# Reordering the token-wise pass of a hybrid block: light expert one tile further ahead, two roots in one GpSimd operation

## Chip, core and metric

The kernel runs on one core of a Trainium2 chip. The metric is the device time in microseconds of one execution of the whole program; lower is better. The core has five instruction queues: TensorE (PE; its weight loads are shown as PEld), VectorE (DVE), ScalarE (ACT), GpSimd (POOL) and SyncE (SP), which here issues the transfers. They meet only through semaphores.

## What is computed

The program is attention block a, feed-forward, attention block b, feed-forward, on 32 sequences of 512 tokens with 256 features. The part that the change touches runs twice, once behind each attention block, token by token. Cut to what matters:

```python
# feed-forward, called on layernorm(x); x = x + light_out + heavy_out
def rms_norm(x, gamma):
    norm = jnp.maximum(jnp.linalg.norm(x, axis=-1, keepdims=True), 1e-12)
    return x / norm * x.shape[-1] ** 0.5 * gamma
def feed_forward(x, gamma, w1, b1, w2, b2):
    h = jax.nn.gelu(rms_norm(x, gamma) @ w1 + b1, approximate=False)
    return h @ w2 + b2
light_out = feed_forward(x, light_gamma, light_w1, light_b1, light_w2, light_b2)   # 256 -> 128 -> 256
s = jnp.einsum('bnd,d->bn', x, routing_token)      # picks 256 tokens a sequence for the heavy expert
...
# ahead of the first pass: y = cell_out @ W_out, x = x + y, where cell_out = Sq * silu(Sq)
```

The layernorm has no gain, so its result and the rms norm of that result both follow from one mean and one variance a token: std, 1/sqrt(var + eps) and their product give one scale and one shift.

## The kernel before

`light_phase` is called twice: as pass "la" (`first` is true: it also forms cell_out, multiplies by W_out and adds x) and as pass "lb". A tile n is one sequence: 512 tokens as 4 groups of 128 partitions, 256 features each; NB = 32 tiles a pass. A tile goes through these functions, each written on the engine that runs it (x1 is the tile behind the first residual, xr the normalised tile):

- SP: `load_cell`, `load_x` (four buffers xt), `store_x2`, `store_xr`.
- ACT `silu_parts` (tanh and square of the cell's output, two buffers ot, one th, one osq), DVE `silu_square` (their combination oo), PE `turn_o` (8 transposes into PSUM tile pa), ACT `put_o` (copy oT), PE `output_layer` (16 matmuls into pb). These only in pass la.
- DVE `normalise`: x1 = x + pb (la only), bn_stats and bn_aggr on the four groups (tile mv), then a wait for POOL, which takes two powers with an addition between them (lines 861, 862, 865), then five small operations that end in rscale and shift.
- ACT `scale_x` (four activations, xr), PE `turn_x` (8 transposes into the same pa), ACT `put_x` (xrT), PE `hidden` (into pc), ACT `gelu`, PE `light` (bias rows L901, second layer L905, into pd), DVE `residual` (xo = x1 + pd), and DVE `score` (dot product with the routing token).

The order of each queue is written out by hand: `steps` runs `step(m, b)` with n = 4m + b for all queues alike, first for j from -2, then a loop, then the tail. What step n does is which functions stand in `step`, in which order, and for which tile: n - 1, n, n + 1 or n + 2. Every `wait` is for a semaphore that counts tiles; pa, pb, pc, pd, th, osq, oo, oT, xrT, mv, rscale and shift exist once, so a later tile also waits for the reader of the earlier one.

Of the kernel before, what the change touches and what calls it, by code (L numbers as in the profile page):

```python
# [16 lines left out]
P = 128  # L17
NB = 32
# [679 lines left out]
def light_phase(nc, tag, xin, cell, W_out, gamma, w1, b1, w2, b2, token, x2, xr_rows, s_rows):  # L698
# [6 lines left out]
    with ExitStack() as ctx:  # L705
# [25 lines left out]
        std = sb("std", [P, 4])  # L731
        veps = sb("veps", [P, 4])
        halves = sb("halves", [P, 2, 4])
        rstd = sb("rstd", [P, 4])
# [24 lines left out]
        st_done, ag_done, ve, r1, r2, r3, r4, r5, scale_done, xr_done = map(  # L759
            sem, ("st", "ag", "ve", "r1", "r2", "r3", "r4", "r5", "r6", "xr"))  # L760
# [16 lines left out]
        def steps(eng, step):  # L777

            for j in range(-2, 4):
                step(j // 4, j % 4)  # L780
            with eng.Fori(1, NB // 4 - 1) as m:
                for b in range(4):
                    step(m, b)
            for j in range(NB - 4, NB + 1):
                step(j // 4, j % 4)

        @block.sync
        def _(sp):
# [37 lines left out]
            def step(m, b):  # L826
                if valid(m, b + 2):
                    load_x(m + (b + 2) // 4, (b + 2) % 4)
                if first and valid(m, b + 3):
                    load_cell(m + (b + 3) // 4, (b + 3) % 4)  # L830
                if valid(m, b - 1):
                    store_x2(m + (b - 1) // 4, (b - 1) % 4)
                if valid(m, b):
                    store_xr(m, b)
# [13 lines left out]
        def _(pool):  # L848
# [6 lines left out]
            def step(m, b):  # L855
                n = m * 4 + b
                if valid(m, b):
                    pool.wait_ge(ag_done, n * 4 + 4)
                    wait(pool, scale_done, n * 2)
                    pool.sem_inc(passed, 1)  # L860
                    nc.gpsimd.tensor_tensor(std[:], mv[:, :, 1], halves[:, 0], ALU.pow).then_inc(r2, 1)
                    nc.gpsimd.tensor_scalar(veps[:], mv[:, :, 1], LN_EPS, None, ALU.add).then_inc(ve, 1)
                    pool.wait_ge(ve, n + 1)
                    pool.sem_inc(passed, 1)
                    nc.gpsimd.tensor_tensor(rstd[:], veps[:], halves[:, 1], ALU.pow).then_inc(r1, 1)
# [4 lines left out]
        def _(pe):  # L870
# [55 lines left out]
            def step(m, b):  # L926
                n = m * 4 + b
                if valid(m, b - 1):
                    hidden(n - 1)
                if first and valid(m, b + 1):  # L930
                    turn_o(n + 1)
                if valid(m, b - 1):
                    light(n - 1)
                if first and valid(m, b + 1):
                    output_layer(n + 1)
                if valid(m, b):
                    turn_x(n, b % 2, n + 2 if valid(m, b + 1) else NB)
# [9 lines left out]
        def _(dve):  # L947
# [28 lines left out]
            def normalise(n, e, f, uses):  # L976
# [8 lines left out]
                wait(dve, xr_done, n * 4)  # L985
# [4 lines left out]
                dve.wait_ge(r1, n + 1)  # L990
                dve.wait_ge(r2, n + 1)
                nc.vector.tensor_tensor(norm[:], std[:], rstd[:], ALU.mult).then_inc(r3, 1)
# [6 lines left out]
                nc.vector.scalar_tensor_tensor(rscale[:], inv[:], 16.0, rstd[:], ALU.mult, ALU.mult).then_inc(scale_done, 1)  # L999
# [17 lines left out]
            def step(m, b):  # L1017
                n = m * 4 + b
                if first and valid(m, b + 1):
                    silu_square(n + 1)  # L1020
                if valid(m, b):
                    normalise(n, b % 2, b, m)
                if valid(m, b - 1):
                    score(n - 1, (b - 1) % 2)
# [7 lines left out]
        def _(act):  # L1032
# [33 lines left out]
            def step(m, b):  # L1066
                n = m * 4 + b
                if valid(m, b - 1):
                    put_x(n - 1)
                if first and valid(m, b + 1):  # L1070
                    put_o(n + 1)
                if valid(m, b - 1):
                    gelu(n - 1)
                if first and valid(m, b + 2):
                    silu_parts(n + 2, b % 2, m * 2 + (b + 2) // 2)
                if valid(m, b):
                    scale_x(n, b % 2, b, m * 2 + b // 2)
# [896 lines left out]
```

## Time and profile before

| | us |
|---|---|
| median of 3 runs | 8092.14 (8088.13 to 8095.13) |
| the profiled execution, device time | 8094.66 |
| its span in the trace | 8092.9 |
| pass la, first to last turn of an xr tile | 3557.0 to 3934.3 |
| pass lb, first to last turn of an xr tile | 7023.4 to 7311.6 |

The profile is of one execution. Its page gives 6982.8 us of busy TensorE, 4681.5 of VectorE, 3792.0 of ScalarE and 2981.4 of GpSimd in the whole span; most of that lies in stages that the change does not touch (the recurrent scan, attention). The two passes are read by stretch. The timeline lists instructions in order of time and merges neighbours of one kind; the number in brackets is how long the engine had been idle before, and the arrow names the instruction that released it. A merged duration reaches to the end of the last one, which overlaps the start of the next instruction on a pipelined engine.

### The profile page before, as it was taken

How to read it: one execution, taken by the hardware profiler on the slowest of the kernel's cores; microseconds unless marked ns; L12 is line 12 of the kernel's file. 1: busy time of each engine (PE TensorE's matmuls, PEld its weight loads, DVE VectorE, ACT ScalarE, POOL GpSimd, SP SyncE). 2: the span in 40 equal slices, each digit the busy share in tenths (PEclk: the TensorE clock that was granted, in tenths of full speed). 3: DMA queues.
4: the chain of work that ended last, by engine and by line, in shares of the span. 5: the costliest groups of instructions: out<-in, count | busy, mean ns of one | idle time of the engine just before them, and what ended most of it. 6: DMA issues, size and time to landing. Idle time of an engine off the chain costs nothing. (4 is left out here: it accounts for less than half of the span.)

```text
span 8092.9 us, 160088 instructions
## 1 busy us (share of the span) xinstructions
PE 6982.8 (86%) x56680; PEld 3882.0 (48%) x56680; DVE 4681.5 (58%) x7514; ACT 3792.0 (47%) x5940; POOL 2981.4 (37%) x2952
## 2 busy tenths in 40 slices
PE   6777599999999999978369978899999999771899
PEld 3444255555555555545256645333333333340766
DVE  4666466666666666656441146677777777555211
ACT  3444355555555555545401134466666666533011
POOL 0000477777777777721003400122222222220143
PEclk9999799999999999989759999899999999885699
DMA  8666623322432232235201146433333333350111
GB/s 106 140 142 144 102 43 56 46 43 43 57 45 43 43 59 43 31 97 173 72 23 51 56 128 206 136 87 81 85 86 83 85 84 86 89 171 27 36 56 44
DMA packets 1263315, 653.12 MB, mean 81 GB/s; under 512 B 665302, under 2 KB 1244380, under 8 KB 1261404
## 3 DMA queue, kind: packets, MB, share of 16 engines
q1 hardware_dynamic: 1244508, 597.32, 33.3%
q0 software_dynamic: 18432, 50.36, 2.0%
q8 instruction: 290, 4.75, 0.3%
q14 instruction: 85, 0.70, 0.0%
HBM read 360.37 MB, written 285.54 MB: 80 GB/s over the span
## 5 line engine op out<-in xcount | busy, mean ns | idle before, releaser
L304 DVE TENSOR_TENSOR acc<-acc,state 128x1024 f32<-128x1024 f32 x1024 | 1262.6, 1233 | 501.5 <-PE acc L222 501.5
L319 ACT ACTIVATE state<-acc 128x1024 f32<-128x1024 f32 x1024 | 1048.8, 1024 | 1013.0 <-PE acc L250 1000.8
L1854 DVE TENSOR_REDUCE atmx<-atqp 128x2 f32<-128x1024 f32 x1024 | 1252.6, 1224 | 403.7 <-PE atqp L1773 350.0
L1908 ACT ACTIVATE atal<-atkp 128x512 f32<-128x512 f32 x2048 | 1114.1, 599 | 681.0 <-PE atkp L1782 679.7
L250 PE MATMUL acc<-dm,kr 64*128 64x256 f32 x8192 | 1129.4, 391 | 0.3 <-DVE dm L306 0.2
L193 POOL TENSOR_SCALAR kz<-kbuf,negq 128x512 f32<-128x512 f32 x256 | 655.9, 2562 | 642.5 <-PE acc L250 619.3
L250 PEld LDWEIGHTS acc<-dm,kr 64*128 64x128 f32 x8192 | 786.0, 187 | 68.9 <-issue 1.6
L199 POOL TENSOR_SCALAR kr<-krow,rowaq 128x512 f32<-128x512 f32 x512 | 792.4, 1589 | 0.0
L1752 POOL TENSOR_SCALAR_AFFINE_SELECT atlow<-atal 128x512 f32<-128x512 f32 x512 | 326.2, 637 | 1210.9 <-ACT atal L1908 1210.9
L1782 PE MATMUL atkp<-atqk 99*128 99x512 bf16 x2048 | 692.5, 387 | 53.6 <-DMA atqk<-atrow 3.9
L306 DVE TENSOR_TENSOR dm<-ret,colm 128x256 f32<-128x256 f32 x1024 | 435.3, 425 | 412.6 <-PE ret L232 412.6
L1773 PE MATMUL atqp<-atqk 96*128 96x512 bf16 x2048 | 619.6, 384 | 25.3 <-DMA atqk<-qk_dram 20.7
L240 PE MATMUL sq<-state,qz 128*32 128x256 f32 x8192 | 624.8, 380 | 3.2 <-issue 3.1
L232 PE MATMUL ret<-state,kz 128*32 128x256 f32 x8192 | 624.0, 381 | 0.0
L222 PE MATMUL acc<-rows,spread_b 64*128 64x512 bf16 x2048 | 401.7, 389 | 153.3 <-POOL kr L199 79.6
L195 POOL TENSOR_SCALAR qz<-qbuf,headq 128x512 f32<-128x512 f32 x256 | 525.9, 2054 | 0.0
L323 ACT COPY qo<-sq 128x256 f32<-128x256 f32 x1026 | 382.2, 373 | 193.7 <-PE sq L240 96.2
L222 PEld LDWEIGHTS acc<-rows,spread_b 64*128 64x128 bf16 x2048 | 98.6, 93 | 644.6 <-ACT state L319 514.1
L1794 PE MATMUL atpo<-atal,atone 128*32 128x512 f32 (+3 forms) x4096 | 381.8, 445 | 1.2 <-ACT atal L1908 1.0
L1782 PEld LDWEIGHTS atkp<-atqk 99*128 99x128 bf16 x2048 | 156.4, 96 | 467.5 <-ACT atal L1908 356.7
L240 PEld LDWEIGHTS sq<-state,qz 128*32 128x32 f32 x8192 | 248.1, 111 | 203.8 <-issue 9.3
L165 POOL MEMSET headq<- 128x4 f32 x1 | 0.1, 102 | 888.2 <-POOLq L32 888.2
(333 smaller groups left out, 10236.9 us busy)
## 6 DMA issues: line engine op xcount, KB each, us to landing
qk_dram<-prparts SPq DMA_DIRECT2D x384, 128.0 KB
atqk<-qk_dram SPq DMA_DIRECT2D x256, 192.0 KB, 3.0
atqk<-qk_dram SPq DMA_DIRECT2D x256, 128.0 KB, 2.8
v_rows_dram<-parts SPq DMA_DIRECT2D x32, 768.0 KB, 4.2
b_rows_dram<-parts SPq DMA_DIRECT2D x32, 768.0 KB, 6.7
rows<-v_rows_dram SPq DMA_DIRECT2D x64, 384.0 KB
rows<-b_rows_dram SPq DMA_DIRECT2D x128, 192.0 KB
xt<-in_L_attn_a_x_dram SPq DMA_DIRECT2D x32, 512.0 KB, 7.2
```

The costliest lines, as they stand in the source:

```text
L193: nc.gpsimd.tensor_scalar(kz[:, e, :, :, q::4], kbuf[:, r, :, at].rearrange("p (g c) t -> p t g c", c=8), negq[:, q:q + 1], None, ALU.mult ...
L195: nc.gpsimd.tensor_scalar(qz[:, e, :, :, 8 * q:8 * q + 8], qbuf[:, r, :, at].rearrange("p (g c) t -> p t g c", c=8), headq[:, q:q + 1], No ...
L199: nc.gpsimd.tensor_scalar(kr[:, e, :, :, a, 32 * q:32 * q + 32], krow[:, r, at], rowaq[:, a, q:q + 1], None, ALU.mult).then_inc(expanded, 1)
L232: mm = nc.tensor.matmul(ret[32 * z:32 * z + 32, u, 0:256], kz[:, e, k, 4 * u + z], state[:, par, u, 256 * z:256 * z + 256], start=False, s ...
L240: mm = nc.tensor.matmul(sq[32 * z:32 * z + 32, u, 0:256], weights(4 * u + z), state[:, par, u, 256 * z:256 * z + 256], start=True, stop=Tr ...
L250: mm = nc.tensor.matmul(acc[:, u, 256 * z:256 * z + 256], kr[64 * w:64 * w + 64, e, k, u, a], dm[64 * w:64 * w + 64, u], start=False, stop ...
L304: nc.vector.tensor_tensor(acc[:, u], acc[:, u], state[:, par, u], ALU.mult).then_inc(scaled_ready[u], 1)
L319: nc.scalar.activation(state[:, 1 - par, u], acc[:, u], ACT.Tanh).then_inc(state_ready[u], 1)
L1773: mm = nc.tensor.matmul(qp[:, c % 2, s], qk[0:R3, r, 0, h, qb * P:qb * P + P], qk[0:R3, r, 1, h, :], start=True, stop=True)
L1782: nc.tensor.matmul(kp[:, w % 2], qk[0:R3 + 3, r, 1, h, kb * P:kb * P + P], qk[0:R3 + 3, r, 0, h, :], start=True, stop=True).then_inc(k_don ...
L1854: nc.vector.tensor_reduce(mx[:, e, 0, 2 * c:2 * c + 2], qp[:, c % 2], AX_X, ALU.max, negate=True).then_inc(mx_done, 1)
L1908: nc.scalar.activation(al[:, s, h], kp[:, w % 2], ACT.Exp).then_inc(ex_done, 1)
```

## The change

In all queues, `steps` starts one tile earlier (j from -3). What stands in step n:

- PE: turn_x(n), light(n-1), turn_o(n+2), hidden(n), output_layer(n+2). Before: hidden(n-1), turn_o(n+1), light(n-1), output_layer(n+1), turn_x(n).
- DVE: statistics(n+1), score(n), scales(n+1), silu_square(n+3), residual(n-1). `normalise` is cut in two: `statistics` ends with two new small operations that write the variance, clipped at 0, and the variance plus eps into one tile `variance`; `scales` has the five small operations.
- POOL: one power over 8 elements a partition (variance to 0.5 and variance plus eps to -0.5 into `roots`), in place of two powers over 4 with an addition between them; for tile n+1.
- ACT: silu_parts(n+3), put_x(n), put_o(n+2), gelu(n), scale_x(n+1).
- SP: load_x(n+2), load_cell(n+4), store_x2(n-1), store_xr(n+1).

```diff
-        std = sb("std", [P, 4])
-        veps = sb("veps", [P, 4])
+        variance = sb("variance", [P, 2, 4])
         halves = sb("halves", [P, 2, 4])
-        rstd = sb("rstd", [P, 4])
+        roots = sb("roots", [P, 2, 4])
...
-            for j in range(-2, 4):
+            for j in range(-3, 4):
...
-                if first and valid(m, b + 3):
-                    load_cell(m + (b + 3) // 4, (b + 3) % 4)
+                if first and valid(m, b + 4):
+                    load_cell(m + 1, b)
...
-                if valid(m, b):
-                    store_xr(m, b)
+                if valid(m, b + 1):
+                    store_xr(m + (b + 1) // 4, (b + 1) % 4)
...
             def step(m, b):
                 n = m * 4 + b
-                if valid(m, b):
-                    pool.wait_ge(ag_done, n * 4 + 4)
-                    wait(pool, scale_done, n * 2)
+                if valid(m, b + 1):
+                    pool.wait_ge(var_done, n * 2 + 4)
+                    wait(pool, scale_done, n * 2 + 2)
                     pool.sem_inc(passed, 1)
-                    nc.gpsimd.tensor_tensor(std[:], mv[:, :, 1], halves[:, 0], ALU.pow).then_inc(r2, 1)
-                    nc.gpsimd.tensor_scalar(veps[:], mv[:, :, 1], LN_EPS, None, ALU.add).then_inc(ve, 1)
-                    pool.wait_ge(ve, n + 1)
-                    pool.sem_inc(passed, 1)
-                    nc.gpsimd.tensor_tensor(rstd[:], veps[:], halves[:, 1], ALU.pow).then_inc(r1, 1)
+                    nc.gpsimd.tensor_tensor(roots[:], variance[:], halves[:], ALU.pow).then_inc(roots_done, 1)
 
...
             def step(m, b):
                 n = m * 4 + b
-                if valid(m, b - 1):
-                    hidden(n - 1)
-                if first and valid(m, b + 1):
-                    turn_o(n + 1)
+                if valid(m, b):
+                    turn_x(n, b % 2, n + 2 if valid(m, b + 1) else NB)
                 if valid(m, b - 1):
                     light(n - 1)
-                if first and valid(m, b + 1):
-                    output_layer(n + 1)
+                if first and valid(m, b + 2):
+                    turn_o(n + 2)
                 if valid(m, b):
-                    turn_x(n, b % 2, n + 2 if valid(m, b + 1) else NB)
+                    hidden(n)
+                if first and valid(m, b + 2):
+                    output_layer(n + 2)
...
-            def normalise(n, e, f, uses):
+            def statistics(n, f, uses):
...
                 dve.sem_inc(passed, 1)
                 for t in range(4):
                     nc.vector.bn_stats(stats[:, t], xt[:, f, t]).then_inc(st_done, 1)
-                wait(dve, xr_done, n * 4)
                 for t in range(4):
                     dve.wait_ge(st_done, n * 4 + t + 1)
                     dve.sem_inc(passed, 1)
                     nc.vector.bn_aggr(mv[:, t], stats[:, t]).then_inc(ag_done, 1)
-                dve.wait_ge(r1, n + 1)
-                dve.wait_ge(r2, n + 1)
-                nc.vector.tensor_tensor(norm[:], std[:], rstd[:], ALU.mult).then_inc(r3, 1)
+                dve.wait_ge(ag_done, n * 4 + 4)
+                wait(dve, roots_done, n)
+                nc.vector.tensor_scalar(variance[:, 0], mv[:, :, 1], 0.0, None, ALU.max).then_inc(var_done, 1)
+                nc.vector.tensor_scalar(variance[:, 1], mv[:, :, 1], LN_EPS, None, ALU.add).then_inc(var_done, 1)
+
+            def scales(n, e):
+                dve.wait_ge(roots_done, n + 1)
+                nc.vector.tensor_tensor(norm[:], roots[:, 0], roots[:, 1], ALU.mult).then_inc(r3, 1)
                 dve.wait_ge(r3, n + 1)
                 wait(dve, ss_done, n - 1)
                 nc.vector.tensor_scalar(normc[:, e], norm[:], 16.0, 1e-12, ALU.mult, ALU.max).then_inc(r4, 1)
                 dve.wait_ge(r4, n + 1)
                 nc.vector.reciprocal(inv[:], normc[:, e]).then_inc(r5, 1)
                 dve.wait_ge(r5, n + 1)
-                nc.vector.scalar_tensor_tensor(rscale[:], inv[:], 16.0, rstd[:], ALU.mult, ALU.mult).then_inc(scale_done, 1)
+                wait(dve, xr_done, n * 4)
+                nc.vector.scalar_tensor_tensor(rscale[:], inv[:], 16.0, roots[:, 1], ALU.mult, ALU.mult).then_inc(scale_done, 1)
                 dve.wait_ge(scale_done, n * 2 + 1)
                 nc.vector.scalar_tensor_tensor(shift[:], mv[:, :, 0], -1.0, rscale[:], ALU.mult, ALU.mult).then_inc(scale_done, 1)
 
...
                 n = m * 4 + b
-                if first and valid(m, b + 1):
-                    silu_square(n + 1)
+                ahead = b + 1
+                if valid(m, ahead):
+                    statistics(n + 1, ahead % 4, m + ahead // 4)
                 if valid(m, b):
-                    normalise(n, b % 2, b, m)
+                    score(n, b % 2)
+                if valid(m, ahead):
+                    scales(n + 1, ahead % 2)
+                if first and valid(m, b + 3):
+                    silu_square(n + 3)
                 if valid(m, b - 1):
-                    score(n - 1, (b - 1) % 2)
                     residual(n - 1, (b - 1) % 2, (b - 1) % 4, m * 2 + (b - 1) // 2)
...
             def step(m, b):
                 n = m * 4 + b
-                if valid(m, b - 1):
-                    put_x(n - 1)
-                if first and valid(m, b + 1):
-                    put_o(n + 1)
-                if valid(m, b - 1):
-                    gelu(n - 1)
+                if first and valid(m, b + 3):
+                    silu_parts(n + 3, (b + 3) % 2, m * 2 + (b + 3) // 2)
+                if valid(m, b):
+                    put_x(n)
                 if first and valid(m, b + 2):
-                    silu_parts(n + 2, b % 2, m * 2 + (b + 2) // 2)
+                    put_o(n + 2)
                 if valid(m, b):
-                    scale_x(n, b % 2, b, m * 2 + b // 2)
+                    gelu(n)
+                if valid(m, b + 1):
+                    scale_x(n + 1, (b + 1) % 2, (b + 1) % 4, m * 2 + (b + 1) // 2)
```

TensorE in pass la, one step of the loop, before (lapa, lapb, lapc, lapd are the PSUM tiles; "la" is the pass; oo the gated product, xr the normalised tile):

```order
L887 MATMUL lapc<-laxrT,law1g 128x512 x2
L891 REGISTER_ALU
L895 MATMUL lapa<-laident,laoo 128x128 x8
L901 MATMUL lapd<-lab2p,laones 128x512 x2
L905 MATMUL lapd<-law2s,lahid 128x256 x4
L913 MATMUL lapb<-lawo,laoT 128x256 x8
L917 ISA
L923 MATMUL lapa<-laident,laxr 128x128 x8
```

and in the changed kernel:

```order
L918 MATMUL lapa<-laident,laxr 128x128 x8
L896 MATMUL lapd<-lab2p,laones 128x512 x2
L900 MATMUL lapd<-law2s,lahid 128x256 x4
L886 REGISTER_ALU
L890 MATMUL lapa<-laident,laoo 128x128 x8
L882 MATMUL lapc<-laxrT,law1g 128x512 x2
L908 MATMUL lapb<-lawo,laoT 128x256 x8
L912 ISA
```

The turn of xr (before L923) now stands at the step's start, light (L896, L900) right behind it, and the hidden layer (L882) behind light and the turn of oo; in front of the hidden layer and of the output layer (L908) there is other work of TensorE where there was the other end of their own chain.

VectorE in pass la, the step ahead of the loop, before:

```order
L974 SCALAR_TENSOR_TENSOR laoo<-lath,laosq 128x1024
L980 TENSOR_TENSOR laxt<-laxt,lapb 128x1024
L984 BN_STATS lastats<-laxt 128x6 x4
L989 BN_AGGR lamv<-lastats 128x2 x4
L992 TENSOR_TENSOR lanorm<-lastd,larstd 128x4
L995 TENSOR_SCALAR lanormc<-lanorm 128x4
L997 RECIPROCAL lainv<-lanormc 128x4
L999 SCALAR_TENSOR_TENSOR larscale<-lainv,larstd 128x4
L1001 SCALAR_TENSOR_TENSOR lashift<-lamv,larscale 128x4
L1007 SCALAR_TENSOR_TENSOR laprod,ladot<-laxr,latok 128x256 x4
L1010 TENSOR_TENSOR lass<-ladot,lanormc 128x4
L1015 TENSOR_TENSOR laxo<-laxt,lapd 128x1024
```

and in the changed kernel:

```order
L983 BN_AGGR lamv<-lastats 128x2 x4
L986 TENSOR_SCALAR lavariance<-lamv 128x4
L987 TENSOR_SCALAR lavariance<-lamv 128x4
L1007 SCALAR_TENSOR_TENSOR laprod,ladot<-laxr,latok 128x256 x4
L1010 TENSOR_TENSOR lass<-ladot,lanormc 128x4
L991 TENSOR_TENSOR lanorm<-laroots 128x4
L994 TENSOR_SCALAR lanormc<-lanorm 128x4
L996 RECIPROCAL lainv<-lanormc 128x4
L999 SCALAR_TENSOR_TENSOR larscale<-lainv,laroots 128x4
L1001 SCALAR_TENSOR_TENSOR lashift<-lamv,larscale 128x4
L969 SCALAR_TENSOR_TENSOR laoo<-lath,laosq 128x1024
L1015 TENSOR_TENSOR laxo<-laxt,lapd 128x1024
```

The score (L1007, L1010) moved to between bn_aggr with its two new operations (L986, L987) and the five small ones (L991 to L1001) that read what GpSimd returns.

ScalarE in pass la, one step of the loop, before:

```order
L1049 COPY laxrT<-lapa 128x1024
L1042 REGISTER_ALU
L1044 COPY laoT<-lapa 128x1024
L1054 ACTIVATE lahid<-lapc,lab1c 128x512
L1038 ACTIVATE lath<-laot 128x1024
L1039 ACTIVATE laosq<-laot 128x1024
L1057 ISA
L1063 ACTIVATE laxr<-laxt,lashift,larscale 128x256 x4
```

and in the changed kernel:

```order
L1042 ACTIVATE lath<-laot 128x1024
L1043 ACTIVATE laosq<-laot 128x1024
L1053 COPY laxrT<-lapa 128x1024
L1048 COPY laoT<-lapa 128x1024
L1058 ACTIVATE lahid<-lapc,lab1c 128x512
L1061 ISA
L1067 ACTIVATE laxr<-laxt,lashift,larscale 128x256 x4
```

The two activations on the cell's output moved from behind the gelu (lahid) to the step's start; the four that make xr still stand last, right behind the gelu, now for tile n+1 with the gelu of tile n.

## Rows read from the trace of the kernel before

**Rows 1.** Busy time by stretch (us: PE, PEld, DVE, ACT, POOL; PEclk, DMA share, GB/s).

```profile
3600.00:3880.00 280.00, 225.53 (x1069) 165.46 (x1067) 180.32 (x584) 149.72 (x208) 51.76 (x70) 1.00 0.59 176
7060.00:7280.00 220.00, 165.73 (x526) 88.56 (x524) 126.03 (x552) 88.51 (x143) 52.38 (x70) 0.83 0.54 169
```

**Rows 2.** Turns of the normalised tile in both passes (ns min/median/max; first to last start).

```profile
L923 PE MATMUL lapa<-laident,laxr x256: 272/273/477, 3557.0 to 3934.3; 128*128 128x128 f32 x128
...
L923 PE MATMUL lbpa<-lbident,lbxr x256: 272/273/449, 7023.4 to 7311.6; 128*128 128x128 f32 x128
```

**Rows 3.** Waits, first pass 3600 to 3880 us (total us, times, longest).

```profile
PE lapc L887 <- ACT laxrT L1049: 27.4, 24, 1.3
...
PE lapd L905 <- ACT lahid L1054: 27.1, 23, 1.2
```

**Rows 4.** Timeline, first pass, TensorE, one tile (start us, us, line, [idle before]).

```profile
3710.18 1.98 PE L887 MATMUL lapc<-laxrT,law1g 128*128 128x512 f32 x4 [1.10 <-ACT laxrT L1049]
...
3712.01 1.04 PE L895 MATMUL lapa<-laident,laoo 128*128 128x128 f32 x8
...
3712.97 0.60 PE L901 MATMUL lapd<-lab2p,laones 3*128 3x512 bf16 x2
...
3714.73 1.99 PE L905 MATMUL lapd<-law2s,lahid 128*128 128x256 f32 x8 [1.16 <-ACT lahid L1054]
...
3716.56 3.62 PE L913 MATMUL lapb<-lawo,laoT 128*128 128x256 f32 x16
...
3720.02 1.04 PE L923 MATMUL lapa<-laident,laxr 128*128 128x128 f32 x8
```

**Rows 5.** Timeline, first pass: VectorE and GpSimd.

```profile
3712.66 0.23 POOL L862 TENSOR_SCALAR laveps<-lamv 128x4 f32<-128x4 f32 x1
...
3713.07 1.03 POOL L865 TENSOR_TENSOR larstd<-laveps,lahalves 128x4 f32<-128x4 f32 x1 [0.18 <-POOL laveps L862]
...
3714.14 0.16 DVE L992 TENSOR_TENSOR lanorm<-lastd,larstd 128x4 f32<-128x4 f32 x1 [2.72 <-POOL larstd L865]
...
3715.03 0.43 DVE L1007 SCALAR_TENSOR_TENSOR laprod<-laxr,latok 128x256 f32<-128x256 f32 x1
...
3716.86 1.22 DVE L1015 TENSOR_TENSOR laxo<-laxt,lapd 128x1024 f32<-128x1024 f32 x1
...
3718.00 1.22 DVE L974 SCALAR_TENSOR_TENSOR laoo<-lath,laosq 128x1024 f32<-128x1024 f32 x1
...
3720.29 1.22 DVE L980 TENSOR_TENSOR laxt<-laxt,lapb 128x1024 f32<-128x1024 f32 x1 [1.07 <-PE lapb L913]
...
3722.99 0.41 DVE L989 BATCH_NORM_AGGREGATE lamv<-lastats 128x2 f32<-128x6 f32 x4
...
3723.65 1.01 POOL L861 TENSOR_TENSOR lastd<-lamv,lahalves 128x4 f32<-128x4 f32 x1 [9.55 <-DVE lamv L989]
```

**Rows 6.** Timeline, first pass: ScalarE.

```profile
3714.57 1.06 ACT L1038 ACTIVATE lath<-laot 128x1024 f32<-128x1024 f32 x1
...
3715.52 1.06 ACT L1039 ACTIVATE laosq<-laot 128x1024 f32<-128x1024 f32 x1
...
3721.09 1.01 ACT L1049 COPY laxrT<-lapa 128x1024 f32<-128x1024 f32 x1 [2.56 <-PE lapa L923]
```

**Rows 7.** Timeline, second pass: ScalarE and TensorE.

```profile
7150.84 0.69 ACT L1054 ACTIVATE lbhid<-lbpc,lbb1c 128x512 f32<-128x512 f32 x1 [2.08 <-PE lbpc L887]
...
7153.54 2.07 ACT L1063 ACTIVATE lbxr<-lbxt,lbshift,lbrscale 128x256 f32<-128x256 f32 x4 [2.02 <-DVE lbshift L1001]
...
7155.67 1.09 PE L923 MATMUL lbpa<-lbident,lbxr 128*128 128x128 f32 x8 [2.10 <-ACT lbxr L1063]
...
7157.86 3.42 PE L887 MATMUL lbpc<-lbxrT,lbw1g 128*128 128x512 f32 x4 [1.10 <-ACT lbxrT L1049]
```

**Rows 8.** Timeline, first pass: SyncE issues the store behind a residual.

```profile
3718.23 0.40 SPq L818 DMA_DIRECT2D x_dram<-laxo  x1
```

**Rows 9.** Stretch behind that issue (columns as in rows 1).

```profile
3726.20:3730.00 3.80, 3.29 (x15) 2.93 (x16) 3.53 (x16) 3.80 (x7) 0.00 (x0) 1.00 0.00 0
```

More of the change, by code:

```diff
@@ L758, in light_phase @@
             sem, ("th", "osq", "oo", "oturn", "oT", "y", "xplus"))
-        st_done, ag_done, ve, r1, r2, r3, r4, r5, scale_done, xr_done = map(
-            sem, ("st", "ag", "ve", "r1", "r2", "r3", "r4", "r5", "r6", "xr"))
+        st_done, ag_done, var_done, roots_done, r3, r4, r5, scale_done, xr_done = map(
+            sem, ("st", "ag", "var", "roots", "r3", "r4", "r5", "r6", "xr"))
         dot_done, ss_done, x_turned, xrT_done, h_done, gelu_done, light_done, x2_done = map(
```

## Prediction

> **What bounds the kernel now.** The change touches two passes, so I read them by stretch first [rows 1]: in pass la (3600 to 3880 us) TensorE is busy 225.53 of 280 us at full clock, no other engine above 180.32; in pass lb (7060 to 7280) it is busy 165.73 of 220 at a mean granted clock of 0.83, VectorE 126.03. The turns of the xr tile [rows 2] give the pace: 31 tiles from 3557.0 to 3934.3 are 12.17 us each in la, 31 from 7023.4 to 7311.6 are 9.30 in lb.
>
> Then the timeline of la, one tile on TensorE [rows 4]. From one hidden layer (3710.18) to the next (the turn at 3720.02 + 1.04 + 1.10 of waiting = 3722.16) is 11.98 us. Of that TensorE stands twice: 1.10 before the hidden layer, for the copy of the tile it has just turned, and about 1.16 before the second layer, for the gelu of the hidden layer that it has just made. The waits of the whole stretch say the same [rows 3]: 24 times 1.1 and 23 times 1.2. Start to start, the work itself is: hidden 1.83, turn of oo 0.96, second layer 1.83, output layer 3.46; the turn of xr has the same shape as that of oo, so 0.96; the two bias rows about 0.50 (0.60 with their overlap). Sum **9.54 us**. So la is bound by TensorE plus two round trips to ScalarE in its own order.
>
> In lb the same two round trips exist, and a third: TensorE waits 2.10 for xr, and ScalarE had itself waited 2.02 for VectorE's shift [rows 7], which stands behind two powers and an addition of GpSimd; in la VectorE waits 2.72 for those [rows 5]. There also the clock falls: the hidden layer at 7157.86 took 3.42 where the same four matmuls took 1.98 in la [rows 4, 7]. What came before it was a stop of 2.10, a turn of 1.09 and a stop of 1.10.
>
> **Part 1, order on TensorE in la.** Let t = 0 be the start of turn_x(n), where output_layer(n+1) has just ended. Now: turn_x(n) to 0.96, light(n-1) to 3.29, turn_o(n+2) to 4.25, hidden(n) to 6.08, output_layer(n+2) to 9.54. I test each wait for cover. The copy xrT takes 1.10 from the turn's end to the release; light gives 2.33. The copy oT needs the same 1.1; hidden gives 1.83. The gelu that light reads is a step old. Output_layer's pb is read by VectorE's addition, over by 1.4. What remains is turn_x(n+1), which needs xr(n+1), by two chains:
> - From y(n+1), ended at 0. Today from the output layer's end (3716.56 + 3.62 = 3720.18) to the end of bn_aggr (3722.99 + 0.41) are 3.22 us [rows 4, 5]. Two new operations 0.40 (the small ones follow each other by 0.18, 0.89 for five, and these come behind a wait), hand-over to GpSimd 0.25 (3723.40 to 3723.65), the power 1.8 (below), back 0.04, five small ones 0.89 (3714.14 to the next one at 3715.03), hand-over to ScalarE 0.25 like that to GpSimd, scale_x 2.07, 0.06 to TensorE (7155.61 to 7155.67 in lb [rows 7]): 9.0.
> - From hidden(n), whose end lies at 6.23 (1.98 with its overlap): 0.04, gelu 0.69, scale_x 2.07, 0.06 [rows 7]: 9.1.
> Both end before 9.54, by 0.5 and 0.4.
>
> **Part 2, VectorE's round in la.** 3.22, 0.40, the score 1.83 (3715.03 to 3716.86), a rest of the power 0.3, five small ones 0.89, oo 1.14 (the spacing of two such passes, 3716.86 to 3718.00) and the residual 1.22 [rows 5]: 9.0. The old wait for GpSimd, 2.72 in this tile, is now filled by the score. This round would be the next limit, 0.5 behind TensorE.
>
> **Part 3, the power.** No row shows one over 8 elements. Two over 4 took 1.01 and 1.03, the addition over 4 only 0.23 [rows 5]. Lower bound 1.0 (nothing per element), upper 2.05 (all per element). I take 1.8: the addition's 0.23 is near what any GpSimd operation costs, the other 0.8 looks like work on elements, and doubles. The score covers 1.83 of the 2.1 that the detour takes, so between the bounds VectorE waits 0 to 0.55; with TensorE 0.5 behind as the limit both cost nothing.
> The Trainium skill (GPSIMD Engine Reference, Performance versus the Vector engine) puts GpSimd's elementwise work at a fixed dispatch plus about 2.6 cycles an element; four more elements would then be an estimated 0.01 us and the power 1.0. The rows don't bear that out for a power as against an addition, and by it only VectorE's round would be shorter, 8.7, and the first rival below less likely.
>
> **Part 4, ScalarE and SyncE in la.** ScalarE per step: th and osq 1.06 each, two copies 1.01 each [rows 6], gelu 0.69, scale_x 2.07: 6.9 of 9.54. Its order matters: silu_parts(n+3) starts when scale_x(n) ends, at -0.4, and ends by 1.6; the copy of xr follows to 2.6, and turn_o needs it at 3.29. Slack 0.6. SyncE issues the stores when a residual has ended (3716.86 + 1.22 = 3718.08, store at 3718.23 [rows 5, 8]), then x, then the cell; from 3726.2 on nothing moves [rows 9]. So a cell lands 8.1 us behind the residual. Its reader stood a whole step later; now load_cell(n+4) goes out behind residual(n-2), at about 0, lands by 8.2, and silu_parts(n+4) wants it at 9.1. Covered, with 0.9. If it is late, silu_parts holds the copies queued behind it on ScalarE, and TensorE's turn_o waits for those.
> So la runs at 9.54: (11.98 - 9.54) x 31 = **-76 us**. Bounds: 9.3 (bias rows and gaps smaller), -83; and the first rival's 10.2.
>
> **Part 5, pass lb.** Without the oo work the ring through ScalarE decides: turn 0.96, light 2.33, hidden 1.98, 0.04, gelu 0.69 (0.1 of it overlaps the next), scale_x 2.07, 0.06: 8.0 us at full clock. VectorE: 9.0 less the addition and oo, under 7. GpSimd's chain is off the path. Against it stands the clock. TensorE's stops melt into one of 2.8 us (from hidden's end to the next turn), longer than the 2.10 ahead of the fall above, behind 5.3 of unbroken work. A fall then meets work with no slack. The low share of the time is now (1 - 0.83) x 2 = 34%. If it stays and always meets work, the tile takes 8.0 / (1 - 0.17) = 9.6; if the clock never falls, 8.0. I take 9.0, nearer the upper end, since the one stop is long, but there is one and not three: (9.30 - 9.0) x 31 = **-9 us**, bounds -40 and +10.
>
> **Part 6, the ends.** The last tile of a pass has light(30) between its turn and its hidden layer, 2.33 where 1.10 of waiting was: +1.2 a pass, **+2**. The start has the same chain as before.
>
> **Sum.** -76 - 9 + 2 = -83, against the profiled execution's 8094.66 (1.8 outside its span, 2.5 above the median of the runs): **8012 us**.
>
> **Rivals.** (a) *VectorE becomes the limit in la*: waits inside its longer row of dependent small operations, and a power of 2.05, put 1.2 on its 9.0. Then 10.2 a tile, -55 - 9 + 2: 8032. For it: its slack is only 0.5. Against: the rows already contain such waits. (b) *The clock holds in lb*, 8.0 a tile: -76 - 40 + 2, 7981. Against: the stop of 2.8. (c) *Slower*: the long stop keeps the clock at 1.2 GHz through lb. Its 5.27 us of TensorE work in the ring double, 13.3 a tile: (13.3 - 9.3) x 31 = +124, less 74: 8145. It decides from 11.7 a tile on, where la's gain is used up. Against: at that clock TensorE would be busy 10.5 of 13.3, and in lb it came back to full clock after such runs, since the mean is 0.83. The Trainium skill (TensorE: Matmul & The Clock Gate, Part 1) calls the slow clock the default, which activity releases; by that this rival needs low activity all the time, and the trace agrees with its two levels (3.42 against 1.98). (d) *It doesn't do what it says*: the cell is late or xr(n+1) behind the gelu still stops TensorE, half of la's gain is kept: -38 - 9 + 2, 8050.
>
> **Chances.** Forecast 0.68 (its own range 7975 to 8035), (a) 0.15, (b) 0.08, (c) 0.04, (d) 0.05. The range 7980 to 8045 leaves out (c), (d), half of (b), and little of the rest. A measurement can tell some 0.2%, 16 us, from no change: faster by more 0.92, within it 0.03, slower 0.05.
>
> **What will show it.** In la TensorE's rows follow each other with no waits for the copy of xrT or the gelu, and a turn comes every 9.5 us; if VectorE's addition stands on y with under 0.2 of idle, (a) is right. The power's one row says 1.0 or 2.0. VectorE's wait for GpSimd falls under 0.6. In lb the turn waits for ScalarE's xr 2.7 us or so, and the mean clock is 0.8 to 0.9; at 0.5 (c), at 1.0 (b). ScalarE idle before th for a transfer is (d). I am wrong altogether if TensorE stays below 90% busy in la.

## Result and profile after

| | before | after |
|---|---|---|
| median (us) | 8093.64 (8088.13 to 8100.09) | 8012.24 (8005.69 to 8016.03) |
| the profiled execution | 8094.66 | 8014.41 |
| la, us a tile (first to last turn, by 31) | 12.17 | 9.44 |
| lb, us a tile | 9.30 | 9.40 |

The ratio is 0.9898, with a 95% interval of 0.9881 to 0.9915: faster by 1%, and 0.2 us from the forecast. The two profiled executions differ by 80.25 us where I had 83. That is less exact than it looks, since the terms are not right one by one.

Turns of the normalised tile in the changed kernel, the view of [rows 2]:

```profile
L918 PE MATMUL lapa<-laident,laxr x256: 272/273/472, 3556.0 to 3848.7; 128*128 128x128 f32 x128
...
L918 PE MATMUL lbpa<-lbident,lbxr x256: 272/273/476, 6936.7 to 7228.1; 128*128 128x128 f32 x128
```

Between the same points la shrank from 377.3 to 292.7 us, -84.6; lb grew from 288.2 to 291.4, +3.2; outside these two stretches the differences nearly cancel (-1.0 ahead of la's first turn, -1.1 from la's last turn to lb's first, +3.3 behind lb's last turn), so the sum is the spans' difference, -80.2. The whole gain is in la.

Busy time by stretch, the view of [rows 1], changed kernel:

```profile
3600.00:3830.00 230.00, 229.93 (x1126) 174.16 (x1125) 193.98 (x659) 160.33 (x222) 44.72 (x25) 1.00 0.73 221
7000.00:7200.00 200.00, 140.50 (x463) 84.86 (x464) 118.40 (x536) 78.78 (x131) 34.66 (x22) 0.85 0.53 168
```

In la TensorE is busy 229.93 of 230 us; in lb 140.50 of 200, at a mean granted clock of 0.85, which as a mixture of the two levels is 30% of the time at 1.2 GHz.

Waits of la from 3600 to 3830 us, changed kernel (total us, times, longest); TensorE has none left for ScalarE's copies or the gelu [rows 3]:

```profile
DVE laxt L975 <- PE lapb L908: 12.9, 25, 0.8
...
DVE lanorm L991 <- POOL laroots L860: 11.1, 25, 0.5
...
ACT lath L1042 <- DMA laot<-cell_dram: 1.6, 2, 0.8
```

Timeline of la, changed kernel, one tile, all engines (it answers to [rows 4, 5, 6, 8]):

```profile
3707.83 1.04 PE L918 MATMUL lapa<-laident,laxr 128*128 128x128 f32 x8
3708.03 1.22 DVE L975 TENSOR_TENSOR laxt<-laxt,lapb 128x1024 f32<-128x1024 f32 x1 [0.38 <-PE lapb L908]
...
3708.80 0.60 PE L896 MATMUL lapd<-lab2p,laones 3*128 3x512 bf16 x2
...
3709.33 1.99 PE L900 MATMUL lapd<-law2s,lahid 128*128 128x256 f32 x8
3709.34 0.99 ACT L1053 COPY laxrT<-lapa 128x1024 f32<-128x1024 f32 x1
...
3711.16 1.04 PE L890 MATMUL lapa<-laident,laoo 128*128 128x128 f32 x8
...
3711.67 1.64 POOL L860 TENSOR_TENSOR laroots<-lavariance,lahalves 128x8 f32<-128x8 f32 x1 [7.42 <-DVE lavariance L987]
...
3712.04 1.88 PE L882 MATMUL lapc<-laxrT,law1g 128*128 128x512 f32 x4
...
3713.34 0.16 DVE L991 TENSOR_TENSOR lanorm<-laroots 128x4 f32<-128x4 f32 x1 [0.20 <-POOL laroots L860]
...
3713.76 3.62 PE L908 MATMUL lapb<-lawo,laoT 128*128 128x256 f32 x16
...
3714.54 2.06 ACT L1067 ACTIVATE laxr<-laxt,lashift,larscale 128x256 f32<-128x256 f32 x4
...
3716.51 1.04 ACT L1042 ACTIVATE lath<-laot 128x1024 f32<-128x1024 f32 x1
...
3717.21 1.04 PE L918 MATMUL lapa<-laident,laxr 128*128 128x128 f32 x8
...
3717.48 1.22 DVE L975 TENSOR_TENSOR laxt<-laxt,lapb 128x1024 f32<-128x1024 f32 x1 [0.71 <-PE lapb L908]
```

TensorE's groups start at 3707.83, 3708.80, 3709.33, 3711.16, 3712.04, 3713.76 and 3717.21: 0.97, 0.53, 1.83, 0.88, 1.72 and 3.45 are 9.38 a tile, and none shows idle time. VectorE's addition stood 0.38 and 0.71 before it got y, so VectorE isn't the limit, and its wait for GpSimd is 0.20 here and 11.1 / 25 = 0.44 on the mean.

The stretch after the cell's transfer, the view of [rows 9], changed kernel:

```profile
3715.80:3716.50 0.70, 0.70 (x5) 0.62 (x4) 0.70 (x1) 0.70 (x2) 0.00 (x0) 1.00 0.00 0
```

Nothing moves from 3715.8 on, and th (the first reader of a cell) starts at 3716.51.

Timeline of lb, changed kernel, TensorE, three turns and what hangs between them:

```profile
7079.32 1.09 PE L918 MATMUL lbpa<-lbident,lbxr 128*128 128x128 f32 x8 [2.74 <-ACT lbxr L1067]
...
7080.35 0.60 PE L896 MATMUL lbpd<-lbb2p,lbones 3*128 3x512 bf16 x2
...
7080.88 1.99 PE L900 MATMUL lbpd<-lbw2s,lbhid 128*128 128x256 f32 x8
...
7087.32 1.09 PE L918 MATMUL lbpa<-lbident,lbxr 128*128 128x128 f32 x8 [2.74 <-ACT lbxr L1067]
...
7088.35 0.81 PE L896 MATMUL lbpd<-lbb2p,lbones 3*128 3x512 bf16 x2
...
7089.08 3.43 PE L900 MATMUL lbpd<-lbw2s,lbhid 128*128 128x256 f32 x8
...
7096.97 1.09 PE L918 MATMUL lbpa<-lbident,lbxr 128*128 128x128 f32 x8 [2.74 <-ACT lbxr L1067]
```

One tile takes 8.00 (7079.32 to 7087.32), the next 9.65 (to 7096.97). All of the 1.65 lies in light: bias rows 0.81 for 0.60 and second layer 3.43 for 1.99. The starts of the 32 turns give 31 distances: ten of 8.0, fifteen of 9.6 to 9.7, four of 11.3 (the hidden layer is slow there too), and 9.55 and 10.8 at the pass's start. In the row of 7088.35 the fall comes behind the stop of 2.74 and the turn at full clock. The mean is 9.37 (the 9.40 of the table runs to the last transpose of the last turn, 0.9 us more).

Waits of TensorE for xr in lb, first the kernel before (7060 to 7280 us), then the changed one (6970 to 7190):

```profile
PE lbpa L923 <- ACT lbxr L1063: 22.7, 12, 2.2
...
PE lbpa L918 <- ACT lbxr L1067: 62.9, 23, 2.7
```

In the old order the stop ahead of the turn came in every second tile only (12 times in 220 us, 1.9 each; none between), and the hidden layer was slow, 3.4 to 3.8 us, only behind such a stop; the ones between took 1.98. In the new order a stop of 2.74 stands ahead of every turn.

### The profile page after: what moved, and what is told of

Its sections match the earlier page's. It is cut to its first block and busy times, and to the rows that moved or that the text cites. A ratio compares the mean times of both kernels' runs of the same rounds, so it can differ in the third digit from the quotient of the medians.

```text
span 8012.7 us, 160006 instructions
## 1 busy us (share of the span) xinstructions
PE 6959.7 (87%) x56680; PEld 3889.0 (49%) x56680; DVE 4698.2 (59%) x7642; ACT 3790.9 (47%) x5940; POOL 2940.5 (37%) x2824
## 5 line engine op out<-in xcount | busy, mean ns | idle before, releaser
L1777 PE MATMUL atqp<-atqk 96*128 96x512 bf16 x2048 | 619.6, 384 | 24.7 <-DMA atqk<-qk_dram 20.4
```

The lines of the kernel that those rows point to most:

```text
L1777: mm = nc.tensor.matmul(qp[:, c % 2, s], qk[0:R3, r, 0, h, qb * P:qb * P + P], qk[0:R3, r, 1, h, :], start=True, stop=True)
```

## Experiments

All times are medians of 4 runs each (hidden early and merge alone 10, before with filler 8); the ratio is to the kernel before in the same series. "la" and "lb" are us a tile from first to last turn, "clock" the mean granted clock in lb between them.

| kernel | us | ratio, 95% | la | lb | clock |
|---|---|---|---|---|---|
| before | 8093.64 | 1 | 12.17 | 9.30 | 0.82 |
| changed | 8012.24 | 0.9898 (0.9881, 0.9915) | 9.44 | 9.40 | 0.84 |
| changed, again | 8019.29 | 0.9912 (0.9895, 0.9928) | 9.44 | 9.40 | 0.84 |
| two powers | 8019.39 | 0.9912 (0.9896, 0.9929) | 9.59 | 9.60 | 0.82 |
| no split | 8040.97 | 0.9940 (0.9924, 0.9957) | 10.22 | 9.60 | 0.82 |
| hidden early in la | 8105.78 | 1.0016 (1.0007, 1.0026) | 12.11 | 9.60 | 0.82 |
| filler in lb, 11 | 8029.73 | 0.9927 (0.9910, 0.9943) | 9.45 | 9.89 | 0.99 |
| filler in lb, 5 | 7981.46 | 0.9857 (0.9841, 0.9874) | 9.48 | 8.08 | 0.98 |
| light late in lb | 8145.83 | 1.0062 (1.0045, 1.0079) | 9.48 | 13.40 | 0.62 |
| merge alone | 8085.40 | 0.9987 (0.9978, 0.9997) | 12.16 | 8.64 | 0.88 |
| two hidden tiles | 7993.60 | 0.9873 (0.9856, 0.9889) | 9.44 | 8.62 | 0.87 |
| two hidden tiles, filler 3 | 7968.94 | 0.9844 (0.9827, 0.9860) | 9.45 | 7.80 | 0.98 |
| before, filler in lb, 4 | 8076.55 | 0.9975 (0.9964, 0.9986) | 12.17 | 8.60 | 0.99 |

**Two powers** (one part undone).

```diff
-                    nc.gpsimd.tensor_tensor(roots[:], variance[:], halves[:], ALU.pow).then_inc(roots_done, 1)
+                    nc.gpsimd.tensor_tensor(roots[:, 0], variance[:, 0], halves[:, 0], ALU.pow).then_inc(root_done, 1)
+                    nc.gpsimd.tensor_tensor(roots[:, 1], variance[:, 1], halves[:, 1], ALU.pow).then_inc(roots_done, 1)
...
+                dve.wait_ge(root_done, n + 1)
                 dve.wait_ge(roots_done, n + 1)
```

> The changed kernel, but with two powers of 4 elements on GpSimd again (the clipping and the eps stay on VectorE). Theory: GpSimd's detour lies beside the score, so 2.0 us (two of 1.0) in place of 1.64 to 1.91 costs VectorE 0.1 to 0.4 a tile, and TensorE is the limit in la: 9.4 us a tile, whole kernel 8008 to 8022. Rival, the merged power carries part of the gain: the tile grows by what the detour grows, 0.4 in both passes, 8035 or more.

The groups of GpSimd's powers, changed kernel (busy us, mean ns | idle before them):

```profile
L860 POOL TENSOR_TENSOR laroots<-lavariance,lahalves 128x8 f32<-128x8 f32 x32 | 57.6, 1800 | 260.4 <-DVE lavariance L987 260.4
...
L860 POOL TENSOR_TENSOR lbroots<-lbvariance,lbhalves 128x8 f32<-128x8 f32 x32 | 52.4, 1637 | 247.6 <-DVE lbvariance L987 247.6
```

and with two powers:

```profile
L861 POOL TENSOR_TENSOR laroots<-lavariance,lahalves 128x4 f32<-128x4 f32 x32 | 37.2, 1162 | 252.8 <-DVE lavariance L989 252.8
...
L862 POOL TENSOR_TENSOR laroots<-lavariance,lahalves 128x4 f32<-128x4 f32 x32 | 33.1, 1035 | 0.0
```

In la the merged power takes 1.80 where two took 1.16 + 1.04 = 2.20; most of the 0.4 lies beside TensorE's work, but VectorE's wait for GpSimd grows from 0.44 to 0.90 a tile and la from 9.44 to 9.59, which is 5 us. The medians, 8019.39 against 8012.24 and 8019.29, can't be told apart. lb's 9.60 against 9.40 isn't the powers' doing: "hidden early in la" below, whose lb is that of the changed kernel, has the same 9.60 at the same clock of 0.82. In all three kernels lb's tiles take 8.0, 9.65 and 9.69 in turn; the 9.60 comes from eight distances of over 11 us, where the changed kernel has four.

**No split** (the scales in front of the score again).

```diff
-                if valid(m, b):
-                    score(n, b % 2)
                 if valid(m, ahead):
                     scales(n + 1, ahead % 2)
+                if valid(m, b):
+                    score(n, b % 2)
```

> The changed kernel, but VectorE runs statistics(n+1) and scales(n+1) back to back and the score behind them, so it waits for the power again. Theory: its round in la becomes 9.0 + 1.7 = 10.7 us against TensorE's 9.4, so +1.3 x 31 = +41, about 8053; lb stays at 9.4 since VectorE has slack there. Rival, the split adds nothing once TensorE's order is changed: 8005 to 8020.

Waits of la, 3600 to 3850 us, no split:

```profile
DVE lanorm L991 <- POOL laroots L860: 46.2, 24, 1.9
...
PE lapd L896 <- DVE laxo L1015: 17.8, 24, 0.9
```

VectorE waits 1.9 for GpSimd in each tile, its residual is late, and light waits 0.7 for it (17.8 in 24 tiles): VectorE is the limit and la takes 10.22. The split is worth 0.78 a tile in la, 24 us, and 22 to 29 in the medians. The medians hold a part that isn't the split's, since lb takes 9.60 here too. The expectation had 10.7 and 8053: it set VectorE's own work too high. 10.22 less the 1.9 of waiting is 8.3 us, where I had counted 9.0.

**Hidden early in la** (the other engines keep the new order; hidden(n) stands directly behind turn_x(n) and turn_o(n+2) directly ahead of the output layer).

```diff
-                if valid(m, b - 1):
+                if not first and valid(m, b - 1):
                     light(n - 1)
-                if first and valid(m, b + 2):
-                    turn_o(n + 2)
                 if valid(m, b):
                     hidden(n)
+                if first and valid(m, b - 1):
+                    light(n - 1)
+                if first and valid(m, b + 2):
+                    turn_o(n + 2)
```

> The changed kernel, but in pass la TensorE runs hidden(n) directly behind turn_x(n), and turn_o(n+2) directly ahead of output_layer(n+2); lb as changed. Theory: both copies of ScalarE stand open again, 1.1 us each, la 9.4 + 2.2 = 11.6 a tile, +68, about 8080. Rival, the gain came from VectorE and GpSimd and not from what TensorE does while ScalarE copies: 8005 to 8025.

Waits of la, 3600 to 3880 us, hidden early (the edit is in pass la alone):

```profile
DVE laxt L977 <- PE lapb L908: 56.7, 23, 2.6
...
PE lapb L908 <- ACT laoT L1050: 26.9, 24, 1.2
PE lapc L882 <- ACT laxrT L1055: 25.3, 23, 1.1
```

The expectation had 11.6 and 8080, and la took 12.11. The two uncovered copies are 1.1 each, 2.2 a tile; the other 0.5 is that a group beside a stop takes a longer slot (the hidden layer 1.92 for 1.72, the output layer 3.56 for 3.45, and a turn's end no longer overlaps what follows it). VectorE's longer wait for pb is its slack and costs nothing. All the rest of the change is in this kernel, and it is no faster than before (1.0016). So la's gain hangs on TensorE's order, as in part 1. No run opens the gelu's wait again, which was the second stop of the old order; here the copy of oT stands open in its place.

**Filler in lb**: matmuls into pb, which lb doesn't use, put into TensorE's stop. Nothing reads them. First eleven, then five a tile.

```diff
                 if valid(m, b):
                     hidden(n)
+                if not first and valid(m, b):
+                    for t in range(11):
+                        nc.tensor.matmul(pb[:, t % 4], ident[:], w2s[:], start=True, stop=True)
```

> The changed kernel with 11 extra matmuls of 256 columns (2.4 us at full clock, result unused, into a PSUM tile free in lb) behind hidden(n) in pass lb, in the stop of 2.7 us. Theory: lb's tile of 9.4 is a ring of 8.0 plus what the fallen clock costs; with the stop filled the clock stays at full speed, 8.0 to 8.1 a tile, -42, about 7970, although TensorE has more to do. Rival, lb is held by something else (the load of x, VectorE): 9.4 a tile or more, 8012 to 8030.

The eleven are 22 instructions of 0.22, some 4.8 us, longer than the stop: TensorE was busy 200 us of 200 (from 7000 on) and became lb's limit at 9.89. The size missed its purpose; the clock held.

> The changed kernel with 5 extra matmuls of 256 columns in lb behind hidden(n); result unused. In the run with 11 of them each was two instructions of 0.216 us, 4.9 us in all, which filled TensorE to 9.8 us a tile at full clock, so that run could not show the ring. Five are 2.2 us, less than the stop of 2.7. Theory: the clock stays up and the tile is the ring of 8.0 to 8.1, lb -40, whole kernel about 7972. Rival, something else than the clock stands on top of the ring: lb 9.3 or more a tile, 8010 to 8020.

Timeline of lb, TensorE, filler of five (L933):

```profile
7053.23 1.09 PE L918 MATMUL lbpa<-lbident,lbxr 128*128 128x128 f32 x8 [0.58 <-ACT lbxr L1070]
...
7056.62 1.88 PE L882 MATMUL lbpc<-lbxrT,lbw1g 128*128 128x512 f32 x4
7058.34 2.32 PE L933 MATMUL lbpb<-lbw2s,lbident 128*128 128x256 f32 x10
7061.23 1.09 PE L918 MATMUL lbpa<-lbident,lbxr 128*128 128x128 f32 x8 [0.58 <-ACT lbxr L1070]
```

The filler ends before xr comes, a stop of 0.58 is left, the clock stays full and a tile takes 8.01. Of the 31 distances between turns 30 are 8.00 or 8.01. So the ring of part 5 was right, and the clock costs 9.40 - 8.08 = 1.3 a tile, 41 us. The kernel gets 0.4% faster by doing 2.2 us of useless work in each tile.

**Before, filler in lb** (four, ahead of turn_x): what the clock costs in the old order.

```diff
+                if not first and valid(m, b):
+                    for t in range(4):
+                        nc.tensor.matmul(pb[:, t % 4], ident[:], w2s[:], start=True, stop=True)
                 if valid(m, b):
                     turn_x(n, b % 2, n + 2 if valid(m, b + 1) else NB)
```

> The kernel before with 4 extra matmuls (eight instructions, 1.7 us, result unused) in pass lb ahead of turn_x(n), where TensorE stood 2.1 us. Theory: lb's 9.3 a tile was VectorE's round (its wait for the powers in it), 8.4, plus the clock; with the clock held 8.4 to 8.6 a tile, -24, whole kernel about 8070. With the changed kernel's 8.05 under a held clock this would say that the new order is worth 0.4 a tile in lb, and that the clock took all of it. Rival, the clock cost the kernel before nothing, because TensorE had slack there: 9.2 or more a tile, 8085 to 8100.

Timeline of lb, TensorE, this kernel (L938 is the filler):

```profile
7156.83 1.89 PE L938 MATMUL lbpb<-lbw2s,lbident 128*128 128x256 f32 x8
7158.56 1.04 PE L923 MATMUL lbpa<-lbident,lbxr 128*128 128x128 f32 x8
```

9.30 fell to 8.60, so the clock costs at least 0.7 a tile there. It may be a little more, since the filler is itself in TensorE's path: no turn but the first waits for xr any more, and the turns come every 8.46. VectorE waits for light by only 0.2 a tile (4.4 us in 200, from 7060 on), so from these numbers I estimate the old order without filler and at full clock at 8.4 to 8.6, and the clock's cost at 0.7 to 0.9. With the clock held the whole change (order, split and merge together) is then worth 8.60 - 8.08 = 0.5 a tile in lb at the most. The clock costs 1.3 there in the new order, and the difference took all of that gain.

**Light late in lb** (light(n-1) behind hidden(n), as work for the stop).

```diff
-                if valid(m, b - 1):
+                if first and valid(m, b - 1):
                     light(n - 1)
...
                 if valid(m, b):
                     hidden(n)
+                if not first and valid(m, b - 1):
+                    light(n - 1)
```

> The changed kernel, but in pass lb TensorE runs light(n-1) behind hidden(n), la as changed. Theory: light, 2.3 us, leaves the ring turn, hidden, gelu, scale_x and moves into the stop beside gelu and scale_x. The ring becomes 0.87 + 1.1 (the copy now stands open) + 1.98 + 0.04 + 0.6 + 2.07 + 0.06 = 6.7; TensorE has 5.1 of work in it, two stops of 1.1 and about 0.6, so the clock stays up; then VectorE limits: from a residual's end over statistics, the power, scales, scale_x, turn, hidden and light to the residual two tiles on is 15.0, 7.5 a tile. lb -58, whole kernel about 7954. Rival, the order on TensorE doesn't matter in lb, its time is loads or VectorE: 8000 to 8020. Second rival, the copy's stop brings the clock down all the same: 8.5 or more a tile, 7985 or more.

Timeline of lb, light late:

```profile
7108.66 3.78 PE L882 MATMUL lbpc<-lbxrT,lbw1g 128*128 128x512 f32 x4 [1.10 <-ACT lbxrT L1055]
...
7113.34 3.78 PE L900 MATMUL lbpd<-lbw2s,lbhid 128*128 128x256 f32 x8
...
7117.30 0.69 ACT L1060 ACTIVATE lbhid<-lbpc,lbb1c 128x512 f32<-128x512 f32 x1 [8.70 <-PE lbpd L900]
...
7120.00 1.27 PE L918 MATMUL lbpa<-lbident,lbxr 128*128 128x128 f32 x8 [2.89 <-ACT lbxr L1069]
```

I had overlooked a wait: `hid` exists once, so gelu(n) waits until light(n-1) has read it (ScalarE's 8.70 of idle is released by lbpd, not by lbpc). Light stays in the ring, and the copy's 1.10 comes on top. At full clock that would be about 9.1; it is 13.40, since most groups run at 1.2 GHz (3.78 for the second layer). This kernel has two stops a tile, 2.89 and 1.10.

**Two hidden tiles** mend that: light(n-1) stays behind hidden(n), `hid` gets two buffers, and gelu(n) waits for light(n-2).

```diff
-        hid = sb("hid", [P, 512])
+        hid = sb("hid", [P, 2, 512])
...
-                wait(act, light_done, n)
-                nc.scalar.activation(hid[:], pc[:], ACT.Gelu, bias=b1c[:]).then_inc(gelu_done, 1)
+                wait(act, light_done, n if first else n - 1)
+                nc.scalar.activation(hid[:, h], pc[:], ACT.Gelu, bias=b1c[:]).then_inc(gelu_done, 1)
```

> As the run with light(n-1) behind hidden(n) in lb, but gelu writes two buffers in turn there, so gelu(n) no longer waits for light(n-1), which was the wait that I had overlooked and that put light back into the ring (13.4 us a tile). Theory: ring turn, copy, hidden, gelu, scale_x 6.7; VectorE's ring of 15.0 over two tiles 7.5; TensorE has 5.1 of work in 7.5 with two short stops, so the clock stays up. lb 7.5 to 7.8 a tile, whole kernel 7955 to 7965. Rival, the two stops around a turn bring the clock down as they did in the kernel before: 8.5 to 9.5 a tile, 7985 to 8015.

lb takes 8.62 at a clock of 0.87. The clock still falls, but light is off the ring now: from the seventh distance between turns to the 29th each is 8.4 to 8.7, and none but the first two is over 8.7. That is the rival of the expectation (8.5 to 9.5), not its 7.5 to 7.8.

**Two hidden tiles and filler of three** behind light(n-1), for the rest of the stop.

```diff
+                if not first and valid(m, b):
+                    for t in range(3):
+                        nc.tensor.matmul(pb[:, t % 4], ident[:], w2s[:], start=True, stop=True)
```

> The same with 3 extra matmuls (six instructions, 1.3 us, result unused) behind light(n-1) in lb. If the clock stays up without them, TensorE's work of 6.4 plus the 1.1 of the open copy is 7.5 and the tile 7.5 to 7.8, no gain. If the clock falls without them, they hold it: 7.6 to 7.9 a tile and 20 us or more less than without.

Timeline of lb, TensorE, this kernel:

```profile
7100.79 1.98 PE L882 MATMUL lbpc<-lbxrT,lbw1g 128*128 128x512 f32 x4 [1.10 <-ACT lbxrT L1058]
...
7105.07 1.46 PE L935 MATMUL lbpb<-lbw2s,lbident 128*128 128x256 f32 x6
7106.36 1.04 PE L918 MATMUL lbpa<-lbident,lbxr 128*128 128x128 f32 x8
7108.50 1.99 PE L882 MATMUL lbpc<-lbxrT,lbw1g 128*128 128x512 f32 x4 [1.10 <-ACT lbxrT L1058]
```

The distance of the hidden layers is 7.71 and TensorE's only stop is the copy's 1.10. This is the best version, 7968.94 us, ratio 0.9844 (0.9827 to 0.9860); its filler is now part of the path. Beside the kernel without it, on the same chip, it is 24.7 us faster.

**Merge alone** (the old order everywhere; variance, variance plus eps and the one power).

```diff
-                    nc.gpsimd.tensor_tensor(std[:], mv[:, :, 1], halves[:, 0], ALU.pow).then_inc(r2, 1)
...
-                    nc.gpsimd.tensor_tensor(rstd[:], veps[:], halves[:, 1], ALU.pow).then_inc(r1, 1)
+                    nc.gpsimd.tensor_tensor(roots[:], variance[:], halves[:], ALU.pow).then_inc(roots_done, 1)
```

> The kernel before with only the merged power: two new VectorE operations, one power of 8 elements, orders as before. Theory: VectorE's wait shrinks from 2.7 to some 2.3, but in la VectorE then waits for TensorE anyway (1.07 before), so la stays at 12.0 a tile; in lb up to 0.4 a tile. Whole kernel 8080 to 8095. Rival, the shorter chain is what shortened la: 8060 or less.

Waits of lb, merge alone:

```profile
DVE lbnorm L990 <- POOL lbroots L860: 58.2, 31, 1.9
```

la stays at 12.16, as before. In lb it brings 0.66 a tile, more than the 0.4 of its expectation. VectorE's wait for GpSimd fell by 0.8, from 2.7 (65.5 us in 24 tiles) to 1.9, and the two new operations take some 0.25 of that back; but the clock, 0.88 for 0.82, went up with it, and I can't part the two. The median is 12.2 under the kernel before, less than the 20 that lb's turns show. The trace shows where the rest stays: in the routing behind lb, 49 rounds between VectorE and ScalarE that the edit doesn't touch. The first operation of a round, merge alone and then before:

```profile
L1189 DVE TENSOR_SCALAR rbnm<-rbsmax,rbna x49: 201/201/202, 7304.3 to 7414.9; 32x1 f32<-32x1 f32 x49
...
L1191 DVE TENSOR_SCALAR rbnm<-rbsmax,rbna x49: 200/202/202, 7326.8 to 7426.6; 32x1 f32<-32x1 f32 x49
```

The rounds take 110.6 us for 99.8, although each operation is as long as before. In the other traces and in the first routing of this one they take 99.8 or 99.9; the cause is open.

**Changed, again**, beside the last kernels on their chip.

> The changed kernel once more beside the others: 8005 to 8016; la 9.42 a tile, lb 9.4 to 9.6, depending on how the clock's falls meet the tiles.

8019.29, 7 above the first and 3 above the expected range: the medians of one kernel in two series lie as far apart as that, and differences under it aren't read from them.

## Why the prediction was right, step by step

- **Part 1, right, a little short.** The waits left were none. The tile is 9.38 where I had 9.54: I took each group's slot from its place in the old order, the hidden layer's behind a wait; unhindered, the hidden layer's is 1.72 and not 1.83. The turn of oo takes 0.88 and not 0.96, because it stands ahead of the hidden layer now; ahead of the bias rows, its old place, a turn still takes 0.97. The others are within 0.03. Turn to turn la gave -84.6 and not -76: 0.16 x 31 = 5 are those slots. The rest is the pass's start, which I had left as it was: 377.3 - 31 x 11.98 = 5.9 us above the steady pace before, 292.7 - 31 x 9.38 = 1.9 now.
- **Part 2 and rival (a), decided against (a).** VectorE waits 0.5 for y on the mean (12.9 in 25 tiles), as its 0.5 of slack said. "No split" shows what (a) is like, with another cause for VectorE's lateness: 10.22, and (a) was given 10.2; that these agree is chance, since (a) added 1.2 us to a round of 9.0, and here 1.9 us of waiting stand beside 8.3.
- **Part 3, right.** 1.80 on the mean in la, 1.64 in lb, where I took 1.8. By the page of the Trainium skill (GPSIMD Engine Reference, Performance versus the Vector engine) the power was estimated at 1.0; the trace doesn't agree, it shows 1.8 for 8 elements against 1.0 to 1.2 for 4. VectorE's wait was 0.2 to 0.54 (under 0.6).
- **Part 4, right, rival (d) out.** The transfers ended by 8.0 us behind the turn (3715.8 - 3707.83; 8.2 forecast), 0.7 ahead of th (0.9). ScalarE waited for a cell twice, 1.6 us in all.
- **Part 5, wrong: this is the step that failed**, "I take 9.0 ... -9 us". The ring of 8.0 is exact, and the clock is low for about as long as I kept it (32% of the time by the 0.84, 34% assumed). What was mis-sized is the part of that time that meets work on the ring: 9.40 and +3. Two tiles of three meet a fall, and each costs 1.65 because its light is on the ring: (2 x 9.67 + 8.0) / 3 = 9.1. The four tiles of 11.3 and the one of 10.8, in which the hidden layer is slow too, make it 9.4. That lies nearer to the bound of 9.6, a fall that always meets work, than to the 9.0 taken. I had argued "there is one and not three", and that rests on a misread row: of the three stops of the old order only the copy's 1.1 stood in each tile, the gelu's was 0.2 in lb (4.6 us in 19 waits), and the 2.1 of [rows 7] stood in every second tile. So the long stops, behind which the clock fell, didn't become fewer but doubled. Rival (b)'s ring was right (8.0; the filler of five gave 8.08) but needs the stop filled. That its 7981 meets the 7981.46 of that run is partly chance, since la's -85 for -76 is in it too. Rival (c) didn't come: the clock is 0.84. Its 13.3 and 8145 stand beside the 13.40 and 8145.83 of "light late", but that kernel has another ring (9.1 at full clock) and a second stop, so this match is chance.
- **Part 6, right for la, short for lb.** SyncE's store of the scores, changed kernel:

```profile
3859.42 0.39 SPq L840 DMA_DIRECT2D s_dram<-las_out  x1
```

  It comes 3859.42 - 3848.7 = 10.7 behind la's last turn, where it came 3943.75 - 3934.3 = 9.45 before: +1.3 against +1.2. Behind lb's last turn the same store came at 7238.83 - 7228.1 = 10.7 for 7319.63 - 7311.6 = 8.0 before: +2.7, since the light between the last turn and the last hidden layer ran at 1.2 GHz there (3.42 us for 1.99).

So -85 + 3 + 4 stands against -76 - 9 + 2, and a further -3 lies in stages that the change doesn't touch. Two errors of 9 and 12 in opposite directions made the sum look exact. The mechanism of la and its size were right; that the total came within 3 us is luck, and in lb the forecast had the wrong sign.

## To carry to other kernels

On an in-order queue, put the step of another tile, and not of the same one, behind each hand-over that takes an engine's round trip; here that took two stops of 1.1 us out of a tile, and the tile from 12.17 to 9.44 us. Before shortening a ring in which one engine then stops longer, or in more of the tiles, ask what the clock does behind that stop and whether what runs there is on the ring. Count a stop over the whole stretch before taking it from one tile's rows. And before a step is moved, list the buffers it frees: one that exists once ties it to its old place.

## What the hardware showed that I had not expected

- TensorE's work can pay for itself by the clock alone: five matmuls of no use (2.2 us) into a stop of 2.74 made lb 14% faster (9.40 to 8.08).
- The loss is a regular pattern, not noise: 8.0, 9.65, 9.69, again and again, with four tiles of 11.3 among them. "Hidden early in la", with the same lb, had eight over 11, and that alone is 9.60 for 9.40.
- With two stops a tile, 2.89 and 1.10, the granted clock stayed at 0.62 on the mean, 1.2 GHz for three quarters of the time, though TensorE was busy 293.7 of 415.3 us.
- An f32 matmul with 256 columns is two instructions of 0.22 us each at full clock, so eleven took twice what I had reckoned.
